# A four-layer graph and expert kernel: straight program in the grouped layer, other part sizes, another order in the scan

## Chip, cores and metric

One core of one Trainium2 chip runs the whole kernel in one launch. The metric is device time in microseconds, from the first to the last instruction and what lies around them; lower is better.

## What is computed

The reference takes `x` of 32 graphs x 256 nodes x 128 features and a weighted adjacency `adj` of 32 x 256 x 256, all float32. It goes through four pairs of layers. Each adds its output to `x` after a layer norm: a power graph layer and a gated expert layer (16 experts, two chosen per token); a grouped graph layer and an expert layer with one expert of 8 per token and a capacity; a recurrent graph layer and an expert layer with two of 8; graph attention and a slice layer, whose middle is a two-way scan over 64 slices per graph. The change touches three of these.

- **Grouped graph layer.** For five groups of the first 25 nodes: mask the adjacency (with self loops) to the group, take the degree of each row, and compute `relu(dinv * A * dinv * y @ W1 + b1)`, then the same with `W2` and `b2`. The five results are added with softmax weights.
- **Expert layers.** Each token goes to its best one or two experts; their outputs are added to `x` with the weight of the choice.
- **Scan.** For each pair of graphs: products of neighbouring slices faded by `exp` of summed decays form a matrix for each of 8 heads, this multiplies the inputs, a gate and an RMS norm follow, and a projection.

## The kernel before, in words

`x` stays in SBUF as 64 tiles of 128 x 128. The layers are stages that follow one another with a barrier between them. In a stage each engine has its own program, in order, and engines meet through semaphores; `done(n)` and `freed(n)` are the counts at which a result is there or a buffer is free.

`grouped_graph_block` (line 950) packs 25 nodes of four graphs into the 128 partitions, which makes 8 packs; a half is 4 packs. A loop over the five groups does on VectorE the masking of the adjacency (line 1097), on TensorE the degree product (1020), on VectorE and ScalarE its inverse root (1100 to 1105), the scaling of `y` (1106), and then for each half the products `spread` (1027), `hidden` (1034), `hidden_spread` (1043) and `out` (1052). VectorE finishes `hidden` in two passes (1110, 1116) and `out` in three (1122, 1125, 1127); ScalarE copies the others out of PSUM (1065, 1069). All groups share one masked adjacency and one scaled `y`, so a group starts when the one before it has ended. The layer norm of the first 25 nodes (1088, 1090) stands ahead of the loop and behind the wait for all loads (1077); the result is added to `x` at the end (1134, 1135).

`expert_block` (line 364) splits the 64 token tiles into three parts (line 352). For each part VectorE takes moments, normalises, picks experts (`choose`, from 720) and gives every token a row (`assign`, from 747). GpSimd then scatters the rows with one indirect DMA per tile and choice (511). When all three parts have their table of experts (792), TensorE, ScalarE and VectorE go through the expert tiles in a program written out tile by tile: 176 tiles with gates in the first layer ("glu"), 88 in the second ("top1"), 152 in the third ("top2"). SyncE loads two tiles of sorted rows at a time (477); the first load of a part waits for all its scatters (474). Once the tiles of a part are stored, GpSimd gathers its rows back (522), and VectorE adds them to `x` two tiles in three turns, from 4 tiles behind the end of that part on (909); what is left follows behind the last tile. The gather of part three can only start behind the last store. In top1 the rows are cleaned of NaN in groups of four (`guarded`, 841).

`scan_slices` (line 2466) has a turn for each of 16 pairs. In turn m it prepares the matrix of pair m+1, finishes y of pair m and projects pair m-1. VectorE's order is line 2655, then `matrix(m+1)` (2626 to 2650) with `gate_t(m-1)` within it, then the three steps of y (2666 to 2669) and line 2671. TensorE's order is `inputs(m+1)`, transposes of m-1 (2567), y of m (2574), output of m-1 (2581). ScalarE takes the `exp` of the decays (2596) and the copy of x (2598), then the sum of squares (2601) and, for the inverse root, `Ln` (2604) and `Exp` (2606), each with a table load. GpSimd multiplies the decays of later pairs (2534).

Of the kernel before, what the change touches and what calls it, by code (L numbers as in the profile page):

```python
# [17 lines left out]
AXX = mybir.AxisListType.X  # L18
# [333 lines left out]
PARTS = (24, 24, 16)  # L352
# [11 lines left out]
def expert_block(nc, core, name, w_up, w_down, gate_w, gate_b, b_up=None, b_down=None, top=2, capacity=None, guard=False, room=None, late=None):  # L364
# [10 lines left out]
    assert all(q % TURNS == 0 for q in Q) and QT * P <= ROWS_MAX  # L375
    with Stage(nc, name) as st:
# [81 lines left out]
        with st.block() as block:  # L458
# [67 lines left out]
            def _(pe):  # L526
# [61 lines left out]
                route(1, 3)  # L588
# [20 lines left out]
            def _(act):  # L609
# [41 lines left out]

                root_of(0, 0, STARTS[1])
                for n in range(4):
                    keep_y_t(n)
                root_of(1, STARTS[1], STARTS[2])
                for n in range(4, FIRST_GROUP[2]):
                    keep_y_t(n)
                exp_of(0)
                root_of(2, STARTS[2], TILES)
                for n in range(FIRST_GROUP[2], GROUPS_ROUTED):  # L660
                    keep_y_t(n)
                exp_of(1)
                exp_of(2)
# [21 lines left out]
            def _(dve):  # L685
# [213 lines left out]
                for n in range(QT):  # L899
# [8 lines left out]
                    for p in range(len(PARTS) - 1):  # L908
                        since = n - (Q0[p] + Q[p]) - 4
# [40 lines left out]
def grouped_graph_block(nc, core, adj_t, w1, b1, w2, b2, fusion_w, pair_mask, row_mask):  # L950


    G, HID = len(GROUPS), w1.shape[2]
    HC = HID // P
    HALF = PACKS // 2
    with Stage(nc, "groups") as st:
        a_t = st.sb("adj_t", [P, PACKS, P])
        a_g = st.sb("group_adj_t", [P, PACKS, P])
# [5 lines left out]
        b2_sb = st.sb("b2", [P, G * D])  # L964
        fuse = st.sb("fusion", [P, G])
        stat = st.sb("fusion_stat", [P, 2])
        deg = st.sb("degree", [P, PACKS])
        empty = st.sb("empty", [P, PACKS])
        dinv = st.sb("dinv", [P, PACKS])
        y = st.sb("y", [P, PACKS, D])  # L970
        ys = st.sb("y_scaled", [P, PACKS, D])
        quad0 = st.sb("quad0", [QUAD, PACKS, D])
        u_t = [st.sb(f"spread_t{h}", [P, HALF * P]) for h in range(2)]
        hid = [st.sb(f"hidden{h}", [P, HALF, HID]) for h in range(2)]
        v_t = [st.sb(f"hidden_spread_t{h}", [P, HALF * HC * P]) for h in range(2)]
# [3 lines left out]
        ps_u = st.ps("ps_spread", [P, 512])  # L979
# [3 lines left out]
        cleared, loaded, own, fuse_in, fuse_out = [st.sem(n) for n in ("cleared", "loaded", "vector_steps", "fusion_in", "fusion_exp")]  # L983
        a_ready, deg_ps, deg_ready, root_ready, ys_ready = [st.sem(n) for n in (
            "group_adj_ready", "degree_product", "degree_ready", "root_ready", "y_scaled_ready")]
        u_ps, u_ready, h_ps, h_ready, v_ps, v_ready, o_ps = [st.sem(n) for n in (
            "spread_product", "spread_ready", "hidden_product", "hidden_ready", "hidden_spread_product", "hidden_spread_ready", "out_product")]
        with st.block() as block:
            @block.gpsimd
            def _(pool):  # L990
                nc.gpsimd.memset(a_t[:], 0.0).then_inc(cleared, 1)
                nc.gpsimd.memset(fused[:], 0.0).then_inc(cleared, 1)

            LOADS = 7 + SHARING
            BEFORE = 6 + 2 * SHARING
            OWN = 4 + 2 + 1 + 2 * 3

            @block.sync
            def _(sp):
                def row(a, n):  # L1000
                    return a.rearrange("(a n) -> a n", a=1).to_broadcast([P, n])
                sp.dma_start(w1_sb[:].rearrange("p (g f) -> p g f", g=G), w1.rearrange("g d f -> d g f")).then_inc(loaded, 16)
                sp.dma_start(w2_sb[:].rearrange("p (g c f) -> p g c f", g=G, c=HC), w2.rearrange("g (c p) f -> p g c f", p=P)).then_inc(loaded, 16)
                sp.dma_start(b1_sb[:], row(b1.rearrange("g f -> (g f)"), G * HID)).then_inc(loaded, 16)
                sp.dma_start(b2_sb[:], row(b2.rearrange("g f -> (g f)"), G * D)).then_inc(loaded, 16)
                sp.dma_start(fuse[:], row(fusion_w, G)).then_inc(loaded, 16)
                sp.dma_start(masks[:], pair_mask.rearrange("g p n -> p g n")).then_inc(loaded, 16)
                sp.dma_start(rows[:], row_mask).then_inc(loaded, 16)
# [6 lines left out]
            def _(pe):  # L1015
                mm = nc.tensor.matmul
                with pe.Fori(0, G) as g:
                    pe.wait_ge(a_ready, g + 1)
                    for k in range(PACKS):
                        last = mm(ps_d[:, k:k + 1], a_g[:, k, :], core.ones[:, 0:1], start=True, stop=True)  # L1020
# [1832 lines left out]
```

## Time and profile before

| | before |
|---|---|
| median of 3 runs | 3301.26 us (3299.83 to 3301.75) |
| the profiled execution | 3299.04 us, span 3297.4 us |
| TensorE busy | 2527.4 us, 77% |
| VectorE busy | 1969.8 us, 60% |
| ScalarE busy | 1352.5 us, 41% |
| GpSimd busy | 882.2 us, 27% |
| mean granted TensorE clock | 0.866 of full |
| HBM traffic | 80 GB/s over the span |

The page's slices show which stage is on: each digit is the busy tenth of 82 us. No engine is full over the span, since each stage has another limit, so the stages are read one by one with windows and the timeline. Slices 8 and 9, in which the grouped layer lies, have DMA at 0 and PE at 5 and 6 tenths.

```profile
PE 2527.4 (77%) x17102; PEld 2145.4 (65%) x17102; DVE 1969.8 (60%) x7147; ACT 1352.5 (41%) x3993; POOL 882.2 (27%) x880
PE   5863999156579479999999759993762998958877
DVE  6675355343645868888888743543577982256523
PEclk9976999677679789999999669996875999968799
```

### The profile page before, as it was taken

The numbers are of one execution on the slowest core, as the hardware profiler recorded it, in microseconds if no ns is written. First come the engines' busy times: TensorE is split into PE (matmuls) and PEld (weight loads), VectorE is DVE, ScalarE is ACT, GpSimd is POOL, SyncE is SP. The second block draws the span as 40 slices with busy tenths as digits, with TensorE's granted clock in tenths as the row PEclk, the third lists the DMA queues.
The fourth block names the chain that finished last, engine by engine and source line by source line (L and its number), as shares of the span: only waits on it lengthen the run. The fifth ranks groups of instructions, "written<-read, shape, count | busy, mean of one in ns | idle before, by whom it ended". The sixth has DMA issues, their size and how long they took to land. (4 is left out here: it accounts for less than half of the span.)

```text
span 3297.4 us, 59314 instructions
## 1 busy us (share of the span) xinstructions
PE 2527.4 (77%) x17102; PEld 2145.4 (65%) x17102; DVE 1969.8 (60%) x7147; ACT 1352.5 (41%) x3993; POOL 882.2 (27%) x880
## 2 busy tenths in 40 slices
PE   5863999156579479999999759993762998958877
PEld 4653999145579467777777649992551774447777
DVE  6675355343645868888888743543577982256523
ACT  3422777111169442222222226662652662224433
POOL 0117755400073400000000176555432330032100
PEclk9976999677679789999999669996875999968799
DMA  4331444200424322233332223332110220000044
GB/s 129 122 124 69 136 120 118 80 0 0 110 90 114 93 80 101 102 120 120 123 136 75 65 75 115 110 106 69 49 30 17 96 102 30 0 16 0 0 128 131
DMA packets 249451, 271.82 MB, mean 82 GB/s; under 512 B 41332, under 2 KB 202100, under 8 KB 249204
## 3 DMA queue, kind: packets, MB, share of 16 engines
q1 hardware_dynamic: 227444, 222.67, 21.4%
q0 software_dynamic: 21760, 46.18, 4.6%
q8 instruction: 116, 1.90, 0.2%
q14 instruction: 131, 1.07, 0.1%
HBM read 183.81 MB, written 81.27 MB: 80 GB/s over the span
## 5 line engine op out<-in xcount | busy, mean ns | idle before, releaser
L644 ACT ACTIVATE top_hidden<-top_ps_up,top_b_up 128x128 f32<-128x128 f32 x960 | 274.9, 369 | 100.7 <-PE top_ps_up L573 94.7
L1512 PE MATMUL _scan_ps_reset_candidate<-x,ident 128*128 128x256 f32 (+1 forms) x822 | 260.8, 402 | 1.8 <-PEq L84 1.8
L573 PE MATMUL top_ps_up<-top_rows_t,top_w_up_here 128*128 128x128 f32 x1920 | 257.8, 278 | 0.8 <-ACT top_rows_t L627 0.6
L581 PE MATMUL top_ps_out<-top_w_down,top_hidden 128*128 x1920 | 253.5, 275 | 2.2 <-ACT top_hidden L644 1.4
L522 POOL DMA_INDIRECT top_rows_back<-sorted_out,top_slot x192 | 189.1, 985 | 205.3 <-DMA sorted_out<-top_out 123.0
L500 POOL IOTA top_expert_number_int<- 128x8 int32 x2 | 0.3, 138 | 902.0 <-POOLq L84 902.0
L573 PEld LDWEIGHTS top_ps_up<-top_rows_t,top_w_up_here 128*128 128x128 f32 x1920 | 237.0, 194 | 1.9 <-ACT top_rows_t L627 1.6
L581 PEld LDWEIGHTS top_ps_out<-top_w_down,top_hidden 128*128 128x128 f32 x1920 | 233.5, 192 | 2.9 <-issue 2.9
L813 DVE TENSOR_TENSOR top_out<-top_ps_out,top_b_down 128x128 f32<-128x128 f32 x240 | 69.5, 290 | 224.9 <-PE top_ps_out L581 223.7
L573 PE MATMUL glu_ps_up<-glu_rows_t,glu_w_up_here 128*128 128x128 f32 x1408 | 190.3, 278 | 5.3 <-DVE glu_hidden L803 2.8
L573 PEld LDWEIGHTS glu_ps_up<-glu_rows_t,glu_w_up_here 128*128 128x128 f32 x1408 | 172.3, 193 | 8.7 <-ACT glu_rows_t L627 4.8
L1626 ACT ACTIVATE recur_scan_reset<-_scan_ps_reset_candidate 128x32 f32<-128x32 f32 x256 | 50.6, 198 | 266.2 <-PE _scan_ps_reset_candidate L1512 266.2
L522 POOL DMA_INDIRECT glu_rows_back<-sorted_out,glu_slot x128 | 121.9, 952 | 106.6 <-DMA sorted_out<-glu_out 68.5
L511 POOL DMA_INDIRECT sorted_in<-glu_y,glu_slot x128 | 126.1, 985 | 83.7 <-DVE glu_slot L771 44.9
L511 POOL DMA_INDIRECT sorted_in<-top_y,top_slot x128 | 125.8, 983 | 77.3 <-issue 38.7
L803 DVE TENSOR_TENSOR glu_hidden<-glu_silu,glu_ps_up 128x256 f32<-128x256 f32 x176 | 73.3, 416 | 118.8 <-ACT glu_silu L639 117.4
L1512 PEld LDWEIGHTS _scan_ps_reset_candidate<-x,ident 128*128 128x128 f32 x822 | 127.0, 193 | 7.7 <-issue 6.5
L1512 PEld LDWEIGHTS _scan_ps_reset_candidate<-recur_scan_reset_sum,recur_scan_wh 128*128 128x128 f32 x512 | 76.1, 188 | 84.8 <-DVE recur_scan_reset_sum L1658 84.8
L261 PE MATMUL power_ps_c<-power_cur,power_a_t 128*128 128x128 f32 (+1 forms) x768 | 106.5, 287 | 25.4 <-DMA power_a_t<-in_adj_t 16.8
L1630 ACT ACTIVATE recur_scan_candidate<-_scan_ps_reset_candidate 128x32 f32<-128x32 f32 x256 | 50.6, 198 | 169.1 <-PE _scan_ps_reset_candidate L1512 169.1
L261 PEld LDWEIGHTS power_ps_c<-power_cur,power_a_t 128*128 128x128 f32 x768 | 92.5, 193 | 40.0 <-DMA power_a_t<-in_adj_t 22.5
L632 ACT COPY glu_w_up_here<-glu_w_up 128x512 f32 x176 | 109.3, 622 | 10.9 <-DVEq L792 10.6
(490 smaller groups left out, 6686.2 us busy)
## 6 DMA issues: line engine op xcount, KB each, us to landing
recur_adj_adj<-adj_band_scaled SPq DMA_DIRECT2D x32, 896.0 KB, 4.6
slice_weights<-make_sw SPq DMA_DIRECT2D x32, 512.0 KB, 2.6
spread_sw<-slice_weights SPq DMA_DIRECT2D x32, 512.0 KB, 3.6
recur_scan_push_adj<-in_push_adj SPq DMA_DIRECT2D x62, 256.0 KB
top_rows<-sorted_in SPq DMA_DIRECT2D x120, 128.0 KB
sorted_out<-top_out SPq DMA_DIRECT2D x120, 128.0 KB
recur_adj_adj<-in_far_adj SPq DMA_DIRECT2D x28, 512.0 KB, 4.0
sorted_in<-zeros SPq DMA_DIRECT2D x16, 720.0 KB
```

The costliest lines, as they stand in the source:

```text
L261: last = nc.tensor.matmul(ps_c[s][h][:, 0:width], a_t[s][:, m, h * P:(h + 1) * P], cur[s][:, m, 0:width], start=m == 0, stop=m == HALVES - 1)
L511: nc.gpsimd.indirect_dma_start(core.sorted_in, bass.IndirectOffsetOnAxis(ap=slot[:, k, t:t + 1], axis=0), y(t), None).then_inc(sent[p], 16)
L522: nc.gpsimd.indirect_dma_start(back[:, t % RING, k, :], None, core.sorted_out[0:(Q0[p] + Q[p]) * P, :], bass.IndirectOffsetOnAxis(ap=slot[ ...
L573: last = nc.tensor.matmul(ps_u[n % 2][:, c * P:(c + 1) * P], w_here[n % 2][:, c * P:(c + 1) * P], g_t[n % 2][:], start=True, stop=True)
L581: last = nc.tensor.matmul(ps_o[n % 2][:, 0:D], hid[n % 3][:, c * P:(c + 1) * P], wd[:, bass.ds(expert[n] * (HC * D) + c * D, D)], start=c ...
L632: nc.scalar.copy(w_here[n % 2][:], wu[:, bass.ds(expert[n] * UP, UP)]).then_inc(w_ready, 1)
L644: last = nc.scalar.activation(hid[n % 3][:, c * P:(c + 1) * P], ps_u[n % 2][:, c * P:(c + 1) * P], ACT.Relu, bias=bu[:, bass.ds(expert[n] ...
L803: v.tensor_tensor(hid[n % 3][:], silu[n % 2][:], ps_u[n % 2][:, HC * P:2 * HC * P], ALU.mult).then_inc(hid_ready, 1)
L813: v.tensor_tensor(o[m % 2][:, n % 2, :], ps_o[n % 2][:, 0:D], bd[:, bass.ds(expert[n] * D, D)], ALU.add).then_inc(o_ready, 1)
L1512: return nc.tensor.matmul(out, lhs, rhs, start=start, stop=stop, skip_group_check=True)
L1626: a(r[:], part[:, 0, :, u, :], ACT.Sigmoid).then_inc(r_ready, 1)
L1630: a(cand[:], part[:, 1, :, u, :], ACT.Tanh).then_inc(cand_ready, 1)
```

## The change

In the grouped layer the loop becomes a straight program over ten items (five groups x two halves). Two masked adjacencies, two scaled `y`, two PSUM tiles of `spread` let up to four items be under way. The masking moves to GpSimd; the degrees of all groups come from one set of eight products ahead of the items; the `relu` moves to ScalarE, which also scales; the softmax weights are folded into `dinv_fuse` and `b2`. The layer norm stands ahead of the waits for loads, of which there are now six semaphores in place of one.

In the expert layers the parts are 16, 28 and 20 tiles in place of 24, 24 and 16; the adding of part one starts 36, 12 or 26 tiles behind its end (glu, top1, top2) in place of 4; the count of part one stands after one group of part two, and ScalarE's order follows. In the diff, the loops over `s` are in turn TensorE's, ScalarE's and VectorE's, and the loop over `g` is GpSimd's.

In the scan, TensorE starts a turn with y of m, then transposes, then `inputs(m+1)`; VectorE does y of m ahead of `matrix(m+1)`, and the sums of decays get a semaphore of their own (`fb_ps`). `inputs` computes them first.

```diff
-PARTS = (24, 24, 16)
+PARTS = (16, 28, 20)
...
+    first_adds_after = 36 if gated else 26 if top == 2 else 12
...
-                route(1, 3)
+                route(1, 1)
...
-                        since = n - (Q0[p] + Q[p]) - 4
+                        since = n - (Q0[p] + Q[p]) - (4 if p else first_adds_after)
...
+                for g in range(G):
+                    if g >= 2:
+                        pool.wait_ge(v_ps, 2 * g - 2)
+                    nc.gpsimd.tensor_tensor(a_g[g % 2][:], a_t[:], masks[:, g:g + 1, :].to_broadcast([P, PACKS, P]), ALU.mult).then_inc(a_ready, 1)
...
-                with pe.Fori(0, G) as g:
...
+                for k in range(PACKS):
+                    last = mm(ps_d[:, k * G:(k + 1) * G], a_t[:, k, :], rows[:], start=True, stop=True)
+                last.then_inc(deg_ps, 1)
+                for s in range(-2, ITEMS + 1):
+                    if 0 <= s + 1 < ITEMS:
+                        hidden(s + 1)
+                    if 0 <= s < ITEMS:
+                        spread_hidden(s)
+                    if 0 <= s + 2 < ITEMS:
+                        spread(s + 2)
+                    if 0 <= s - 1 < ITEMS:
+                        outward(s - 1)
...
+                for s in range(-2, ITEMS):
+                    if 0 <= s + 1 < ITEMS:
+                        positive(s + 1)
+                    if 0 <= s + 2 < ITEMS:
+                        act.wait_ge(u_ps, s + 3)
+                        nc.scalar.copy(u_t[s % 2][:], ps_u[s % 2][:]).then_inc(u_ready, 1)
+                    if 0 <= s < ITEMS:
+                        act.wait_ge(v_ps, s + 1)
+                        for j in range(2):
+                            last = nc.scalar.copy(v_t[s % 2][:, j * 512:(j + 1) * 512], ps_v[j][:])
...
+                for s in range(-1, ITEMS + 2):
+                    if 0 <= s - 2 < ITEMS:
+                        outward(s - 2)
+                    if 0 <= s + 1 < ITEMS:
+                        hidden(s + 1)
+                    if s >= 1 and s % 2 and (s + 3) // 2 < G:
+                        scale_y((s + 3) // 2)
+                    if s - 2 >= ITEMS - 2:
...
```

The new `outward` of VectorE is four `scalar_tensor_tensor` (out of PSUM) and one into `fused`; the new `hidden` is the four of line 1110. At the end each half is added to `x` by itself. In the scan:

```diff
                 def turn(m, s, inside):
-                    if inside(1):
-                        inputs(m + 1, 1 - s)
-                    if inside(-1):
...
                     if inside(0):
                         pe.wait_ge(mat_ready, done(m))
...
+                    if inside(-1):
+                        pe.wait_ge(ygs_ready, done(m - 1))
...
+                    if inside(1):
+                        inputs(m + 1, 1 - s)
...
                 def turn(m, s, inside):
+                    if inside(0):
+                        act.wait_ge(yg_ready, done(m))
+                        nc.scalar.activation(sq[:], yg[s][:], ACT.Square, accum_out=ss[s][:]).then_inc(ss_ready, 1)
                     if inside(1):
...
                         v.tensor_tensor(yg[s][:], yg[s][:], z[:, m, :], ALU.mult).then_inc(yg_ready, 1)
+                        mine.end()
+                    if inside(-1):
+                        gate_t(m - 1, 1 - s)
+                    if inside(0):
                         dve.wait_ge(ss_ready, done(m))
                         v.tensor_scalar(ss[s][:], ss[s][:], 1.0 / INNER, 1e-5, ALU.mult, ALU.add).then_inc(ms_ready, 1)
-                        mine.end()
+                    if inside(1):
+                        matrix(m + 1, 1 - s)
```

## Rows read from the trace of the kernel before

**Rows 1.** Windows, the grouped layer (us, busy time and count by engine, clock, DMA).

```profile
643.00:855.00 212.00, 111.74 (x560) 98.89 (x560) 87.43 (x204) 25.55 (x42) 1.84 (x2) 0.70 0.04 13
```

**Rows 2.** Timeline of the grouped layer: opening, first group, last addition (start, length, what).

```profile
656.75 0.16 DVE L1078 TENSOR_REDUCE groups_fusion_stat<-groups_fusion 128x1 f32<-128x5 f32 x1 [13.30 <-DMA groups_adj_t<-in_adj_t]
...
669.76 1.23 DVE L1097 TENSOR_TENSOR groups_group_adj_t<-groups_adj_t,groups_pair_mask 128x1024 f32<-128x1024 f32 x1 [0.24 <-DVE groups_y L1090]
...
677.08 2.08 PE L1027 MATMUL groups_ps_spread<-groups_group_adj_t,groups_y_scaled 128*128 128x128 f32 x8 [2.47 <-DVE groups_y_scaled L1106]
...
687.71 3.75 PE L1034 MATMUL groups_ps_hidden<-groups_w,groups_spread_t 128*128 x8 [3.14 <-DVE groups_hidden L1116]
...
697.58 1.95 PE L1052 MATMUL groups_ps_out<-groups_w,groups_hidden_spread_t 128*128 x16
...
706.07 1.23 DVE L1097 TENSOR_TENSOR groups_group_adj_t<-groups_adj_t,groups_pair_mask 128x1024 f32<-128x1024 f32 x1 [0.63 <-DVE groups_fused L1127]
...
853.96 1.21 DVE L1135 TENSOR_TENSOR x<-x,groups_quad 32x1024 f32<-32x1024 f32 x1
```

**Rows 3.** Groups of instructions by line, grouped layer (busy us, mean ns, idle before).

```profile
L1110 DVE SCALAR_TENSOR_TENSOR groups_hidden<-groups_ps_hidden,groups_dinv,groups_b 128x256 f32<-128x256 f32 x40 | 16.6, 477 | 58.9 <-PE groups_ps_hidden L1034 58.9
...
L1122 DVE SCALAR_TENSOR_TENSOR groups_out<-groups_ps_out,groups_dinv,groups_b 128x128 f32<-128x128 f32 x40 | 11.3, 344 | 27.8 <-PE groups_ps_out L1052 27.8
L1069 ACT COPY groups_hidden_spread_t<-groups_ps_hidden_spread 128x512 f32<-128x512 f32 x20 | 10.7, 589 | 67.9 <-PE groups_ps_hidden_spread L1043 67.9
```

**Rows 4.** Windows, the stretch of the first group in which the clock is full.

```profile
693.90:707.50 13.60, 6.58 (x55) 6.04 (x54) 6.34 (x16) 3.43 (x5) 0.00 (x0) 1.00 0.01 2
```

**Rows 5.** Timeline of glu: slots of part one, last table, first rows, last gathers.

```profile
243.31 0.19 DVE L771 TENSOR_SCALAR glu_slot<-glu_slot_float 128x48 uint32<-128x48 f32 x1
...
293.53 0.18 DVE L791 TENSOR_SCALAR glu_expert_of_tile<-glu_tile_expert 1x48 uint32<-1x48 f32 x1
...
311.04 0.69 PE L565 MATMUL glu_ps_rows<-ident,glu_rows 128*128 128x128 f32 x2 [25.50 <-DMA glu_rows<-sorted_in]
...
597.92 0.95 POOL L522 DMA_INDIRECT glu_rows_back<-sorted_out,glu_slot  x1 [16.81 <-DMA sorted_out<-glu_out]
...
636.86 0.95 POOL L522 DMA_INDIRECT glu_rows_back<-sorted_out,glu_slot  x1 [0.30 <-issue]
```

**Rows 6.** Timeline of top1 and top2: first rows, last table, two guarded additions.

```profile
939.73 0.66 PE L565 MATMUL top_ps_rows<-ident,top_rows 128*128 128x128 f32 x2 [7.44 <-DVEq L792]
...
1131.82 0.69 DVE L861 TENSOR_TENSOR x<-x,top_safe 128x512 f32<-128x512 f32 x1
...
1138.96 0.69 DVE L861 TENSOR_TENSOR x<-x,top_safe 128x512 f32<-128x512 f32 x1
...
1925.01 0.17 DVE L791 TENSOR_SCALAR top_expert_of_tile<-top_tile_expert 1x40 uint32<-1x40 f32 x1
...
1949.40 0.69 PE L565 MATMUL top_ps_rows<-ident,top_rows 128*128 128x128 f32 x2 [29.92 <-DMA top_rows<-sorted_in]
```

**Rows 7.** Scan: windows of two neighbouring turns, and its timeline.

```profile
2989.00:3001.60 12.60, 12.04 (x64) 11.46 (x65) 8.10 (x18) 5.69 (x11) 0.00 (x0) 0.65 0.00 0
3001.60:3016.10 14.50, 11.04 (x77) 8.90 (x75) 9.22 (x17) 5.68 (x11) 6.69 (x8) 0.96 0.00 0
...
2936.53 0.49 DVE L2655 TENSOR_SCALAR scan_yg<-scan_yg,scan_sum_square 128x512 f32<-128x512 f32 x1 [2.88 <-ACT scan_sum_square L2606]
...
3003.46 1.90 PE L2574 MATMUL scan_ps_y<-scan_x,scan_matrix 128*128 128x64 f32 x16
...
3004.66 2.49 DVE L2639 TENSOR_TENSOR scan_fade<-scan_fade,scan_cb 128x512 f32<-128x512 f32 x2
...
3018.41 1.28 DVE L2639 TENSOR_TENSOR scan_fade<-scan_fade,scan_cb 128x512 f32<-128x512 f32 x2
...
3134.01 0.48 DVE L2655 TENSOR_SCALAR scan_yg<-scan_yg,scan_sum_square 128x512 f32<-128x512 f32 x1 [2.88 <-ACT scan_sum_square L2606]
```

**Rows 8.** The page's costliest groups, a product of the straight expert program.

```profile
L573 PE MATMUL top_ps_up<-top_rows_t,top_w_up_here 128*128 128x128 f32 x1920 | 257.8, 278 | 0.8 <-ACT top_rows_t L627 0.6
```

More of the change, by code:

```diff
@@ new lines, in spread @@
+                def spread(n):
+                    g, h = divmod(n, 2)
+                    if h == 0:
+                        pe.wait_ge(a_ready, g + 1)
+                        pe.wait_ge(ys_ready, g + 1)
+                    if n >= 2:
+                        pe.wait_ge(u_ready, n - 1)
+                    for k in range(HALF):
+                        last = mm(ps_u[n % 2][:, k * P:(k + 1) * P], ys[g % 2][:, h * HALF + k, :], a_g[g % 2][:, h * HALF + k, :], start=True, stop=True)
+                    last.then_inc(u_ps, 1)
@@ new lines, in hidden @@
+                def hidden(n):
+                    g = n // 2
+                    if n == 0:
+                        pe.wait_ge(in_here, 32)
+                    else:
+                        pe.wait_ge(h_sum, 2 * n)
+                    pe.wait_ge(u_ready, n + 1)
+                    for k in range(HALF):
+                        last = mm(ps_h[k // 2][:, k % 2 * HID:(k % 2 + 1) * HID], u_t[n % 2][:, k * P:(k + 1) * P],
+                                  w1_sb[:, g * HID:(g + 1) * HID], start=True, stop=True)
+                    last.then_inc(h_ps, 1)
@@ new lines, in spread_hidden @@
+                def spread_hidden(n):
+                    g, h = divmod(n, 2)
+                    if n >= 1:
+                        pe.wait_ge(v_ready, n)
+                    pe.wait_ge(h_ready, n + 1)
+                    for k in range(HALF):
+                        for c in range(HC):
+                            last = mm(ps_v[k // 2][:, (k % 2 * HC + c) * P:(k % 2 * HC + c + 1) * P],
+                                      hid[n % 2][:, k, c * P:(c + 1) * P], a_g[g % 2][:, h * HALF + k, :], start=True, stop=True)
+                    last.then_inc(v_ps, 1)
@@ new lines, in outward @@
+                def outward(n):
+                    g, h = divmod(n, 2)
+                    dve.wait_ge(o_ps, n + 1)
+                    for k in range(HALF):
+                        last = v.scalar_tensor_tensor(out[:, k, :], ps_o[:, k * D:(k + 1) * D], dinv_fuse[:, h * HALF + k, g:g + 1],
+                                                      b2_sb[:, g, :], ALU.mult, ALU.add)
+                    last.then_inc(o_taken, 1)
+                    dve.wait_ge(o_taken, n + 1)
+                    part = fused[:, h * HALF:(h + 1) * HALF, :]
+                    if g == 0:
+                        mine.step(v.tensor_scalar(part, out[:], 0.0, None, ALU.max))
+                    else:
+                        mine.step(v.scalar_tensor_tensor(part, out[:], 0.0, part, ALU.max, ALU.add))
@@ L2623, in gate_t, with matrix @@
                                     ALU.mult).then_inc(g_ready, 1)
[L2625 removed]
+                def matrix(m, s):
                     mine = Own(dve, matrix_steps, m, 5)
[L2627 removed]
+                    dve.wait_ge(fb_ps, done(m))
                     for q in range(2):
```

291 lines of the change are left out of this document (133 added, 158 removed).

## The prediction, made before the changed kernel was run

> **What bounds the kernel now.** I read the windows by stage first, then the timeline of each stage that the diff touches. In the grouped layer no engine is full: TensorE works 112 of 212 us, VectorE 87, and half of TensorE's clock is missing part of the time [rows 1]. The timeline says why. Group one runs from 669.76 to 706.07, 36.3 us, and each step in it waits for the one before on another engine; the next group begins when the last is added [rows 2]. Ahead of the first group VectorE waits 13.3 us for the last of the loads and then has 13 us of work, most of it the layer norm, which needs none of them [rows 2]. So this stage is a chain, 677.1 (first `spread`) to 855.2 (end of the last addition).
>
> In glu the first rows reach TensorE at 311.0 although the last table was there at 293.7: it waits for the load that waits for part one's 48 scatters. In top2 it is the same, 1949.4 against 1925.2; in top1 it is not, there TensorE waits for the table alone [rows 5, 6]. Behind the last tile GpSimd sends 32 gathers, one per 1.256 us (38.94 us for 31 steps) [rows 5].
>
> In the scan two turns alternate, 12.6 and 14.5 us. VectorE works 8.1 and 9.2 of them, and 2.88 us of its idle time is before line 2655, where ScalarE's table loads stand in its chain [rows 7].
>
> **Grouped layer, opening.** The eight ops of layer norm, as wide as line 1097's and so of 1.23 us each [rows 2], move into the wait for loads: 9.8 us. The adjacency is now loaded third of all, behind two tiny loads, and no longer behind 2.6 MB of weights. VectorE starts at 645 and has norm and softmax done at about 656.3, the addition of the self loops at 657.5. From the end of the mask at 671.0 to the first `spread` at 677.1 it was 6.1 us for degree, root and scaling [rows 2]; that stays, with five columns in place of one. First `spread` at 663.9 (0.3 for the new waits) in place of 677.1, so 13 us earlier. If the adjacency comes late the gain here is 10, if all goes well 14.
>
> **Grouped layer, items.** TensorE per item: `out` 16 instructions in 1.95 us at the full clock [rows 2, 4], `hidden_spread` the same number and size, so 1.95; `hidden` 3.75 and `spread` 2.08 at the half clock [rows 2], so 1.9 and 1.05 at the full one (estimates, halves). Sum 6.85 us, or 13.5 at the half clock. VectorE per item: 4 x 0.415 for line 1110 (16.6 / 40), 4 x 0.28 for line 1122 (11.3 / 40) [rows 3], one addition of 512 columns, 0.69 as line 861's [rows 6], half a scaling of 1.23 [rows 2]: 4.1 us. ScalarE: two copies of 0.59, one more for `spread`, four `relu` of about 0.4 [rows 3], 3.4 us. GpSimd masks once in two items. With four items under way the slowest engine sets the pace, so TensorE does, and being nearly always busy it should hold the full clock.
>
> The sum: first `spread` 663.9; the first two items fill the pipe, partly at the half clock, until the third item's `hidden` at about 681; eight steps of 6.85 are 55, to 736; the last `hidden_spread` and the `out` of item nine 3.9, to 740. Then VectorE has 12 us of its own: two items of 1.9 and two halves of additions of 4.2 (the eight ops of before took 7.9 us with two halves in one). End at 752; I add 2 us for waits between engines, 754 against 855.2: 101 us saved. Bounds: all at the full clock and no waits, 106; if TensorE stays at the half clock for all eight steps, 8 x 6.65 = 53 less, so 48. I take the full clock, since this engine's own stretch in the first group, 13.6 us long with TensorE half busy, already had it [rows 4].
>
> **What the masking on GpSimd costs.** Five multiplications of 1024 columns leave VectorE (6 us), and meet VectorE's ops with two SBUF inputs. The scan shows that price: two fades take 2.49 us with GpSimd at work and 1.28 without [rows 7]. Six us of slack per item hide it on both engines. A late mask would hold `spread` and all that is queued behind it on TensorE, `out` among them, but `spread_hidden` of the item that frees the buffer stands a whole item ahead.
>
> **Expert layers.** VectorE's routing work is the same in sum, so the last table stays where it is. Part one is now 16 tiles: its slots are there some 6 us before 243.5 (four tiles less to normalise and ops a third narrower; [rows 5] has the present time), 32 scatters of the gathers' 1.26 to 1.3 us, so they have landed at about 281 and the table at 293.7 ends last. First rows at 294.3 + 1 for ScalarE's copies of weights, 295.3 against 311.0: 15.7 us saved. The tiles themselves keep their pace: the same 176, and 44 tiles are added between them where it was 48. Behind the end, 20 tiles are gathered in place of 16, 8 x 1.256 = 10.0 us more. The later start of adding costs nothing: the ring of 8 tiles is full then. Sum for glu -6.
>
> top2: 1949.4 becomes about 1926 (table at 1925.2, copies 0.8), 23.4 saved, tail 10.0 more, -13. The scatters of part one end at about 1922; those of part two (56) at about 1995, and its first rows are wanted behind 40 tiles of about 1.9 us, about 2008: 13 us of cover; with that cover gone all loads and stores queued on SyncE would wait too. top1: the table already ends last, so nothing is saved at the front. Its tail adds groups of four tiles 7.14 us apart [rows 6] and gets one more: +7. The three layers: -12. Bounds: -5, if pace is lost to the denser second part, to -17.
>
> **Scan.** In the new turn ScalarE's `Ln` and `Exp` for m run while VectorE makes the matrix of m+1, so the 2.88 us before line 2655 go. What is late next is VectorE itself: 9.2 us of work with GpSimd beside it [rows 7]. Waits that stay: y's product takes 1.90 [rows 7] from the moment the matrix is ready, of which 1.35 are covered by lines 2634, 2655 and 2666, so 0.6; the fades (two `exp` of 512 columns, 0.59 each as line 1069's [rows 3], behind `fb_ps`; the ops on `near` run beside them) 0.5; some fourteen hand-overs of 0.05 to 0.1, 1.2. Sum 11.6 us a turn. TensorE has about 10.0 us of work at the full clock in it, idle for less than 2, so it should hold it. Before: from 2936.53 to 3134.01 are 15 turns of 13.17 [rows 7]. 15 x 1.57 = 23.5; the first turn is not chained behind a norm (about 6.5 us), and the last norm comes 7.5 us after its matrix in place of a turn (4). Sum 34. Bounds: no contention at all, 10.4 us a turn, 52; no gain per turn, 10.
>
> **The sum:** -101 - 12 - 34 = -147, against the profiled execution 3299.04 - 147 = 3152. The median of the runs is 2.2 us above that execution, so 3154. About 0.2%, 6.6 us, is what a measurement of this kernel can tell from no change.
>
> **Rivals.**
>
> *Half clock in the grouped layer.* Each item's hand-overs leave gaps, and the clock falls as it does now in every group. For it: 0.70 as the mean now [rows 1]. Against it: TensorE would be near 100% busy even then. Price 53: 3207. Chance 6%.
>
> *Items don't overlap.* Each engine's queue is in order; if `hidden(s+1)` waits for a sum that waits for `out`, an item takes its own chain of about 17 us, and the stage keeps its length but for the opening. Price 88: 3242. I followed the order on all four engines and found every wait met half an item ahead. Chance 4%.
>
> *The scan gains little, GpSimd takes it.* x of m+1 now comes just before VectorE's longest stretch, and GpSimd's work for a later pair starts there in every turn; now the work for two pairs (6.69 us) falls into one turn and none into the next [rows 7]. If VectorE is held for all 3.35 us of a pair, not for 1.2, a turn is 11.6 + 2.15 = 13.8 and the scan saves nothing per turn: 15 x 2.15 = 32, 3186. For it: the turn with GpSimd in it is 1.9 us longer than the other [rows 7]; against it, that same turn shows VectorE only 1.1 busier. Chance 15%. The Trainium skill's page SBUF — State Buffer, section Who interferes with whom, says the pair of ports is an exclusive lock and a VectorE op with two SBUF inputs contends with a GpSimd op that reads; the trace agrees that it costs, 2.49 against 1.28.
>
> *The experts' front gain is not there.* The first load goes early, but then waits on part two's scatters or SyncE's queue: 39 us lost, 3193. Chance 8%; the cover is 13 us.
>
> *Slower than before.* The straight program of the grouped layer starves its sequencers for code: what was one body of 112 products is now 496 in a row. It decides from 147 / 10 = 15 us per item on, so that an item takes as long as 22 and the stage over 240 us; at 16 us it would be 3301 + 9 + some, 3310. Against it: the expert tiles are straight programs too, and their products follow one another at 278 ns with 0.8 us of idle time in 1920 [rows 8]. Chance 2%. By the Trainium skill's page Runtime: NRT & Kernel Launch, section Instruction fetch mechanics, sequential code is fetched ahead and it is a branch that stalls; those tiles agree.
>
> **Chances.** The forecast 62% (its own range 3138 to 3172), scan 15, front 8, half clock 6, no overlap 4, slower 2; 3 are left for faster than 3138 or mixtures. All but the slower one end below 3290. So faster 0.96, same 0.01, slower 0.03. The range takes the forecast, the scan and the front rival: 3130 to 3195.
>
> **What would show it.** Grouped layer: first `spread` near 664, `out` products 6.9 us apart, windows with clock 1.00 from about 680, the last addition before 760. If they stand 13 apart the clock failed; if 17, the overlap. glu: first rows right behind the last table with a VectorE releaser, and 40 gathers behind the last store; top1's last addition 7 us later in its stage. Scan: line 2655 with no idle time and its instances 11.6 us apart, clock 1.00 throughout. The forecast is wrong if the total is outside 3130 to 3195, and its reasons are wrong if the grouped layer gives under 80 or the scan under 15.

## The result, and the profile after

The changed kernel takes 3165.25 us (median of 3 runs, 3160.56 to 3167.16) where the kernel before takes 3301.26: 0.9586 of it, with an interval of 0.9564 to 0.9608. That is 136 us less. It is 11 us above the forecast of 3154 and inside its range of 3130 to 3195. The sum was near; two of its three terms were not, and each of the three lies outside the bounds that the prediction had set for it. Run again with the last experiments, the changed kernel took 3166.54 (0.9599 [0.9581, 0.9616]).

The page after, its busy times and slices of 79 us:

```profile
PE 2491.0 (79%) x17038; PEld 2111.7 (67%) x17038; DVE 1962.1 (62%) x7084; ACT 1365.0 (43%) x4025; POOL 911.8 (29%) x884
PE   5866999275895699999998699954636979768877
DVE  5676456357348788888888734444686963257623
PEclk9975999686797899999998599977777999868899
```

VectorE has 8 us less to do of 1970 and TensorE 36 less of 2527, yet the span is 134 shorter: what went is idle time. The slices are too coarse for more, so the stages are cut by their first and last instructions. Length in us, in the profiled executions:

| stage | before | after | difference | forecast |
|---|---|---|---|---|
| glu | 444.6 | 432.0 | -12.6 | -6 |
| grouped layer | 210.2 | 103.1 | -107.1 | -101 |
| top1 | 293.9 | 295.5 | +1.6 | +7 |
| top2 | 443.3 | 430.3 | -13.0 | -13 |
| scan | 245.8 | 243.9 | -1.9 | -34 |
| all others | | | about -1 | 0 |

The grouped layer gave a little more than forecast, the expert layers twice as much (-24 for -12), and the scan almost nothing.

**Grouped layer.** Windows of the changed kernel: all of the stage, and its steady part (us, then busy time and count of PE, PEld, DVE, ACT and POOL, then clock, DMA share and GB/s, as in [rows 1]).

```profile
633.50:737.00 103.50, 71.40 (x496) 67.16 (x496) 63.60 (x134) 35.16 (x74) 15.45 (x6) 0.83 0.09 27
672.00:731.00 59.00, 53.25 (x418) 51.17 (x417) 37.79 (x92) 26.13 (x57) 9.85 (x3) 1.00 0.00 1
```

Against [rows 1] TensorE's busy share rises from 53% to 90% in the second line, and the granted clock from 0.70 to 1.00: it stays at the 2.4 GHz level from 666.8 to 731.7. The timeline of the same kernel, one item and the ends:

```profile
653.44 2.05 PE L1038 MATMUL groups_ps_spread<-groups_group_adj_t,groups_y_scaled 128*128 128x128 f32 x8 [3.79 <-DVE groups_y_scaled L1133]
...
682.92 1.89 PE L1049 MATMUL groups_ps_hidden<-groups_w,groups_spread_t 128*128 128x256 f32 x8
...
684.65 1.95 PE L1060 MATMUL groups_ps_hidden_spread<-groups_group_adj_t,groups_hidden 128*128 128x128 f32 x16
...
686.44 1.06 PE L1038 MATMUL groups_ps_spread<-groups_group_adj_t,groups_y_scaled 128*128 128x128 f32 x8
...
687.33 1.95 PE L1073 MATMUL groups_ps_out<-groups_w,groups_hidden_spread_t 128*128 128x128 f32 x16
...
689.12 1.89 PE L1049 MATMUL groups_ps_hidden<-groups_w,groups_spread_t 128*128 128x256 f32 x8
...
735.91 0.68 DVE L1204 TENSOR_TENSOR x<-x,groups_quad 32x512 f32<-32x512 f32 x1
```

Read the starts, not the lengths. From one `hidden` to the next it is 6.20 us (689.12 - 682.92), although the lengths of `hidden`, `hidden_spread`, `spread` and `out` add up to 6.85: each kind starts before the one ahead of it has ended in the record. None of the five lines in the middle carries an idle time, so TensorE does not wait within an item. (Its last product ends at 726.8; what is left of the second window is VectorE's.) The first `spread` is 19.9 us behind the start of the stage (633.5); before it was 32.1 (677.08 behind 645.0).

**Experts.** Timeline of the changed kernel, glu: last table, first rows, the first gather behind the last store and the last gather.

```profile
293.74 0.18 DVE L796 TENSOR_SCALAR glu_expert_of_tile<-glu_tile_expert 1x56 uint32<-1x56 f32 x1
...
294.71 0.66 PE L566 MATMUL glu_ps_rows<-ident,glu_rows 128*128 128x128 f32 x2 [9.83 <-DVEq L797]
...
576.46 0.95 POOL L523 DMA_INDIRECT glu_rows_back<-sorted_out,glu_slot  x1 [19.14 <-DMA sorted_out<-glu_out]
...
625.42 0.95 POOL L523 DMA_INDIRECT glu_rows_back<-sorted_out,glu_slot  x1 [0.30 <-issue]
```

The first rows come 1.0 us behind the table and are released by VectorE's queue; in [rows 5] they came 17.5 behind it and were released by the load. From the first to the last gather it is 48.96 us for 39 steps, in place of 38.94 for 31. The same for all three layers, in us, cut at the last table, the first output of a tile and the last one; the tail goes on to the end of the stage, some 3 us behind the last addition:

| | routing | to first output | tiles | tail |
|---|---|---|---|---|
| glu before | 94.8 | 23.6 | 277.9 | 48.2 |
| glu after | 93.9 | 8.7 | 271.2 | 58.1 |
| top1 before | 75.8 | 8.9 | 168.5 | 40.7 |
| top1 after | 71.2 | 9.1 | 167.5 | 47.7 |
| top2 before | 79.6 | 30.8 | 284.5 | 48.3 |
| top2 after | 76.6 | 10.6 | 284.6 | 58.5 |

(The second column holds the first tile's own way to its output, 7 to 8 us, as well as the wait for its rows.)

**Scan.** Windows of the changed kernel: two neighbouring turns, and the last two in which GpSimd has nothing left.

```profile
2887.00:2900.80 13.80, 11.17 (x70) 8.91 (x71) 9.98 (x19) 5.95 (x10) 4.38 (x4) 0.88 0.00 0
2900.80:2915.70 14.90, 14.57 (x71) 11.77 (x71) 9.96 (x19) 5.56 (x10) 4.62 (x4) 0.66 0.00 0
2970.50:2990.80 20.30, 19.19 (x141) 16.32 (x141) 15.88 (x35) 12.05 (x21) 0.00 (x0) 1.00 0.00 0
```

Line 2725 (2655 before) no longer waits for ScalarE, as was intended, but it comes every 13.8 us (mean of eleven turns behind the first; the forecast was 11.6, and before it was 13.17 over all fifteen and 13.5 over the same eleven). Without GpSimd the turn is 10.2 us and the clock 1.00. The timeline of one turn of the changed kernel:

```profile
2889.67 0.79 PE L2619 MATMUL scan_ps_cb<-scan_c_t,scan_xbc 64*128 64x128 f32 x2
...
2890.40 2.06 PE L2621 MATMUL scan_ps_forward<-scan_decay_part,scan_row_mask 128*128 128x512 f32 x2
...
2893.35 0.22 DVE L2702 TENSOR_TENSOR scan_cb<-scan_ps_cb,scan_col_mask 64x63 f32<-64x63 f32 x1 [1.82 <-PE scan_ps_backward L2621]
...
2894.54 1.81 DVE L2707 TENSOR_TENSOR scan_fade<-scan_fade,scan_cb 128x512 f32<-128x512 f32 x2 [0.46 <-ACT scan_fade L2668]
...
2895.77 2.92 POOL L2603 TENSOR_TENSOR scan_decay_part<-mix_decay,scan_col_mask 128x512 f32<-128x512 f32 x2
...
2896.49 2.75 DVE L2710 TENSOR_TENSOR scan_fade<-scan_fade,mix_dt 128x512 f32<-128x512 f32 x2
...
2900.80 2.11 PE L2636 MATMUL scan_ps_y<-scan_x,scan_matrix 128*128 128x64 f32 x16 [2.64 <-DVE scan_matrix L2716]
```

GpSimd starts its two multiplications while VectorE makes the fades, and these take 2.75 us in place of 1.28. TensorE waits 2.64 us for the matrix that follows and starts y at 2900.80, then the clock falls to its lower level (0.50 in 2902.6 to 2912.7, and in 2888.9 to 2892.3 in the turn shown). The sums take longer at that level, and VectorE waits 1.82 us for them. The turn in which TensorE is "busier" (14.57 of 14.90) is the slower one: it has the same 71 products, at a clock of 0.66.

### The profile page after: what moved, and what is told of

The parts are those of the page before. It is cut to its first block and busy times, and to the rows that moved or that the text cites. A ratio compares the mean times of both kernels' runs of the same rounds, so it can differ in the third digit from the quotient of the medians.

```text
span 3163.0 us, 59006 instructions
## 1 busy us (share of the span) xinstructions
PE 2491.0 (79%) x17038; PEld 2111.7 (67%) x17038; DVE 1962.1 (62%) x7084; ACT 1365.0 (43%) x4025; POOL 911.8 (29%) x884
## 3 DMA queue, kind: packets, MB, share of 16 engines
q8 instruction: 119, 1.95, 0.3%
## 5 line engine op out<-in xcount | busy, mean ns | idle before, releaser
L512 POOL DMA_INDIRECT sorted_in<-top_y,top_slot x128 | 126.7, 990 | 73.4 <-issue 38.7
L261 PEld LDWEIGHTS power_ps_c<-power_cur,power_a_t 128*128 128x128 f32 x768 | 92.6, 193 | 40.8 <-DMA power_a_t<-in_adj_t 23.4
L633 ACT COPY glu_w_up_here<-glu_w_up 128x512 f32 x176 | 109.4, 622 | 12.2 <-DVEq L797 11.9
```

What stands on the lines that cost most here:

```text
L261: last = nc.tensor.matmul(ps_c[s][h][:, 0:width], a_t[s][:, m, h * P:(h + 1) * P], cur[s][:, m, 0:width], start=m == 0, stop=m == HALVES - 1)
L512: nc.gpsimd.indirect_dma_start(core.sorted_in, bass.IndirectOffsetOnAxis(ap=slot[:, k, t:t + 1], axis=0), y(t), None).then_inc(sent[p], 16)
L633: nc.scalar.copy(w_here[n % 2][:], wu[:, bass.ds(expert[n] * UP, UP)]).then_inc(w_ready, 1)
```

## The experiments

Each kernel is the changed one with one edit. E1, E4, E5, E6 share one chip, E2, E3, E7, E8 a second, E9, E10, E11 and the second run of the changed kernel a third. So ratios to the kernel before are compared across chips, and times within one.

### E1: the scan as it was

`scan_slices` of before, all else changed.

```diff
+                    if inside(1):
+                        inputs(m + 1, 1 - s)
+                    if inside(-1):
+                        pe.wait_ge(ygs_ready, done(m - 1))
...
                     if inside(0):
...
-                    if inside(1):
-                        inputs(m + 1, 1 - s)
```

> The scan as before, the rest as changed. The profiles put the scan stage at 245.8 us before and 243.9 after, so if the stage windows tell the whole of it, this stands within 5 us of the changed kernel (about 3167). If the new order had gained the 34 us forecast and something else in the change had cost them, this would be about 3199.

3176.71 us, 0.9619 [0.9603, 0.9635], against 0.9586 and 0.9599 of the changed kernel. The new order of the scan is worth 7 to 11 us by the ratios, 2 by the stage's length, and the intervals touch; the forecast 34 us are excluded.

### E4: GpSimd starts later, behind the matrix

```diff
                         pool.wait_ge(x_ps, freed(m))
+                        pool.wait_ge(mat_ready, freed(m))
```

The same work, held back until VectorE's fades are done.

> GpSimd's work for a later pair (line 2603 and its copies) waits also for the matrix, so it falls to the start of a turn, beside y. Theory A (GpSimd beside VectorE's fades is the first cause, the idle time it gives TensorE lets the clock fall, and that is the second): the fades take 1.3 us a pair of ops again, a turn goes from 13.8 to 10.5 to 11.5, clock 1.00 in the steady turns, total 3130 or so. Theory B (the clock falls by itself, since TensorE has too little to do in a turn of this order): the fades are short, but the half-clock stretches stay, a turn 11.8 to 12.5, total 3140 to 3150. Theory C (contention only moves to y's ops): a turn stays over 13, total within 10 us of 3165.

3127.01 us (3118.28 to 3128.35), 0.9463 [0.9446, 0.9481]: 41 to 45 us less than the changed kernel by the ratios, and the best version of all. Windows of this kernel, one turn and thirteen of them:

```profile
2829.90:2840.10 10.20, 9.62 (x70) 8.19 (x70) 8.91 (x17) 5.90 (x11) 3.90 (x4) 1.00 0.01 2
2820.00:2955.00 135.00, 127.15 (x930) 108.42 (x929) 115.39 (x224) 77.02 (x130) 46.65 (x48) 1.00 0.00 0
```

GpSimd does the same four instructions in a turn (3.90 us in place of 4.38 to 4.62), and the turn is 10.2 us. Its timeline:

```profile
2840.21 1.99 PE L2637 MATMUL scan_ps_y<-scan_x,scan_matrix 128*128 128x64 f32 x16 [0.65 <-DVE scan_matrix L2717]
2840.58 1.21 DVE L2732 TENSOR_TENSOR scan_yg<-scan_x,scan_fcd 128x512 f32<-128x512 f32 x1
2841.21 2.48 POOL L2604 TENSOR_TENSOR scan_decay_part<-mix_decay,scan_col_mask 128x512 f32<-128x512 f32 x2
...
2846.20 1.29 DVE L2708 TENSOR_TENSOR scan_fade<-scan_fade,scan_cb 128x512 f32<-128x512 f32 x2 [0.35 <-ACT scan_fade L2669]
2847.63 1.29 DVE L2711 TENSOR_TENSOR scan_fade<-scan_fade,mix_dt 128x512 f32<-128x512 f32 x2
```

The contention has not gone (line 2732 takes 1.21 us where the changed kernel's line 2731 takes 0.69). Most of it has moved to where VectorE would wait for y's product anyway. TensorE's wait ahead of y falls from 2.64 to 0.65 us, and the clock holds; half clock is granted for 11.3 us of the 155 between first and last norm (62.5 of 196 in the changed kernel). The stage takes 198.9 us in place of 243.9.

### E5: GpSimd starts behind y

```diff
+                        pool.wait_ge(yg_ready, freed(m))
```

> As the last, but GpSimd waits for y of the pair (yg_ready) and so starts 3.5 us later in the turn, beside VectorE's ops that read PSUM. Theory A: better than behind the matrix if y's ops with two SBUF inputs pay there, worse if its end still meets the first fade: a turn between 10.3 and 11.5, total 3125 to 3140. Theory B: 11.8 to 12.5. Theory C: over 13.

3133.13 us, 0.9486 [0.9471, 0.95]. Turns of 10.7 to 10.8 us, two of 11.8; the stage takes 205.7. A later start does the same in kind and is a little worse.

### E6: the multiplications taken out of the turns

They are made for the first two pairs only, ahead of the loop, so later pairs use old decays; the copies of x stay where they were.

```diff
+                for s in range(2):
+                    for k in range(2):
+                        g.tensor_tensor(part[s][k][:], decay[:, s, k * HEADS:(k + 1) * HEADS].unsqueeze(2).to_broadcast([P, HEADS, SLICES]),
...
-                        for k in range(2):
-                            g.tensor_tensor(part[s][k][:], decay[:, m, k * HEADS:(k + 1) * HEADS].unsqueeze(2).to_broadcast([P, HEADS, SLICES]),
```

> GpSimd multiplies the decays of the first two pairs only and later pairs use them again (that part of the computation is left out); its copies stay. Theory A: the last turns of the changed kernel, which have no GpSimd work, show 10.2 us with the clock at 1.00, so a turn is 10.2 to 10.8 here, 15 turns of 3.2 us less, total near 3117. Theory B: 11.8 or more with the clock still falling in each turn. If a turn stays at 13 or more, neither GpSimd nor what follows from it is the cause.

3133.34 us, 0.9492 [0.9469, 0.9516]; turns of 10.7 to 10.8 us and three of 12.4. With that work gone from beside the fades the kernel gains 31 to 35 us by the ratios, so GpSimd's work there is a cause. But leaving out two thirds of it (1.5 us of copies a turn are left of 4.4 to 4.6) is no better than moving all of it, as E4 does. The copies still begin beside the fades, and TensorE waits 1.10 us ahead of y. I had expected turns of 10.2 to 10.8 throughout and about 3117.

### E7: TensorE's idle time filled

Twelve transposes whose results nobody uses, at the end of each turn of TensorE.

```diff
+                    if inside(1):
+                        for _ in range(12):
+                            nc.tensor.transpose(ps_g[:, 0:P], core.ident[:], core.ident[:])
```

> TensorE does 12 transposes more at the end of each turn of the scan, into a PSUM tile that is free then; their results are not used. They fill 1.8 of the 2.6 us for which it is idle. If the half-clock stretches follow from that idle time, the clock stays at 1.00 in the steady turns and a turn goes from 13.8 to 12.0 to 12.5: what is left above 10.2 is then GpSimd's contention. If the clock is not the point, a turn stays at 13.8 or gets longer by what the transposes overrun.

3160.34 us, 0.9574 [0.9559, 0.9588], 4 to 8 us less than the changed kernel by the ratios, with intervals that overlap. It parts the two costs. Windows of this kernel, one turn at the full clock, and its fades in that turn:

```profile
2900.00:2912.00 12.00, 10.92 (x85) 9.44 (x84) 9.69 (x18) 5.95 (x11) 4.13 (x5) 1.00 0.00 0
```

```profile
2896.89 1.84 DVE L2710 TENSOR_TENSOR scan_fade<-scan_fade,scan_cb 128x512 f32<-128x512 f32 x2 [0.46 <-ACT scan_fade L2671]
...
2898.87 2.75 DVE L2713 TENSOR_TENSOR scan_fade<-scan_fade,mix_dt 128x512 f32<-128x512 f32 x2
```

With a full clock and the contention as it was, a turn takes 12.2 us. The changed kernel has such turns too, among its longer ones: 2861.0 to 2873.2, with a clock of 1.00. So of the 3.6 us between the changed kernel's 13.8 and E4's 10.2, contention is 2.0 and the lower clock that follows from it 1.6. The other turns stay at 13 to 15 us with 34.1 us of half clock, so filling the gap is no way to mend it.

### E2: the grouped layer as it was

> The grouped layer as before, the rest as changed. The stage is 107 us shorter in the profile of the changed kernel (from 645.0 to 855.2 before, 633.5 to 737 after). If nothing of it is given back elsewhere the total is 3272; if the stages around it gained or lost by it, it differs by more than 5 us from that.

`grouped_graph_block` of before in the changed kernel:

```diff
-        a_g = [st.sb(f"group_adj_t{j}", [P, PACKS, P]) for j in range(2)]
+        a_g = st.sb("group_adj_t", [P, PACKS, P])
```

(and so on through the block). 3270.1 us, 0.9913 [0.9898, 0.9928]: 0.0314 to 0.0327 more than the changed kernel, 104 to 108 us. The layer's gain is its own and depends on nothing else in the change.

### E3: the parts and their order as they were

```diff
-PARTS = (16, 28, 20)
+PARTS = (24, 24, 16)
...
-    first_adds_after = 36 if gated else 26 if top == 2 else 12
```

> The expert layers as before (parts of 24, 24, 16, adding 4 tiles behind, the count after three groups), the rest as changed. The stage windows give 12.5 (glu), 13.1 (top2) and 1.9 us (top1 with the recurrent layer): 3165 + 27 = 3192 if that is the parts alone. The forecast said 12 in all: 3177.

3196.75 us, 0.9686 [0.9669, 0.9702]: 29 to 33 us more than the changed kernel. My sum had 12 for this. The edit also puts back the count and ScalarE's order in the routing, so it takes three things together.

### E8: adding starts at 4 tiles behind part one

```diff
-    first_adds_after = 36 if gated else 26 if top == 2 else 12
+    first_adds_after = 4
```

> Adding of part one starts 4 tiles behind its end again in all three expert layers, the parts stay 16, 28, 20. Theory D (in glu the tiles between gained 6.7 us because VectorE no longer waits for a gather while its out holds TensorE up): glu's tiles take 5 to 12 us longer and VectorE shows waits for rows back in part one; top1 and top2 lose too where GpSimd is still scattering when the adding should begin, 10 us or more each. Rival (the later start is worth nothing, the fewer tiles added between are all of it): within 3 us of the changed kernel.

3240.19 us, 0.9816 [0.9803, 0.983]: 72 to 76 us more than the changed kernel by the ratios. The tiles take 307.2 us in glu (271.2) and 322.5 in top2 (284.6); top1 loses 3. VectorE's waits during glu's tiles, first of the changed kernel (302.6 to 573.8), then of E8 (301.2 to 608.4; us in all, times, longest):

```profile
DVE glu_hidden L808 <- ACT glu_silu L640: 114.3, 132, 2.0
DVE x L822 <- DMA glu_rows_back<-sorted_out,glu_slot: 14.9, 16, 2.4
```

```profile
DVE glu_hidden L808 <- ACT glu_silu L640: 101.8, 123, 2.2
DVE x L822 <- DMA glu_rows_back<-sorted_out,glu_slot: 63.6, 30, 30.3
```

The two lines together are 36.2 us more, and the tiles take 36.0 more. In it is one wait of 30.3 us for the rows of the first gather: GpSimd is still scattering parts two and three until 405, and its gathers stand behind that. VectorE's queue is in order, so the next tiles' work waits with it, and TensorE too. Window of E8 across that wait:

```profile
380.00:410.00 30.00, 1.26 (x12) 1.02 (x10) 0.78 (x3) 1.80 (x5) 22.99 (x24) 0.57 0.16 59
```

### E9: parts of 16, 32, 16

```diff
-PARTS = (16, 28, 20)
+PARTS = (16, 32, 16)
```

> Parts of 16, 32, 16. Theory E (the tail costs 2 x 1.256 us per tile of part three in glu and top2 and 7.1 us per four in top1, and the front needs only a small part one): tails 10, 10 and 7 us shorter, fronts as now, total about 3138. Rival F (part two's 64 scatters, 81 us, are now late for its first load): in glu and top2 TensorE waits at tile 48 and 40 for up to 10 us, and in glu three tiles of part two are added behind the end: total 3150 to 3165.

3182.76 us, 0.9651 [0.9622, 0.9681], 16 more than the changed kernel beside it. glu gains 5 (tail 48.4 in place of 58.1), as hoped. top2 loses 10: its tiles take 294.6, since SyncE waits for part two's scatters, which the changed kernel does not in this stretch. Waits of this kernel, SyncE in 1805 to 1910:

```profile
SPq L478 <- DMA sorted_in<-top_y,top_slot: 70.8, 2, 61.1
```

And a cost that neither theory had: in top1 and top2 the guarded additions that part three leaves behind the end are in groups of four, now seven groups where there were six, so top1's tail is 52.3 us (47.7) and top2's 55.7, a gain of 3 where glu has 10. The three stages add up to 11 of the 16.

### E10: E4 and E9 together

```diff
-PARTS = (16, 28, 20)
+PARTS = (16, 32, 16)
...
+                        pool.wait_ge(mat_ready, freed(m))
```

> The same parts with GpSimd's work in the scan behind the matrix, as in e4. The two lie in other stages: the sum of both gains, 38 us from e4 and what the parts alone give. Under theory E about 3100, under F 3112 to 3127.

3135.21 us, 0.9498 [0.9482, 0.9513]. The scan takes 198.8, as in E4, and the parts lose as in E9. Both effects add, and E4 alone stays the best.

### E11: the count of part one as late as before

```diff
-                route(1, 1)
+                route(1, 3)
...
-                keep(second - 2, second + 1)
+                keep(second - 2, second + 3)
```

> The count of part one stands after three groups of part two again, ScalarE's order with it, all else as changed. Theory G (top1's and top2's last table came 4.7 and 3.1 us sooner because of the earlier count, behind which VectorE waited 3.98 us in top1): the tables are about that much later again, total 5 to 9 us more than the changed kernel. Rival: the tables come sooner because part one is smaller, and nothing moves by over 2 us.

3169.95 us, 0.9605 [0.9589, 0.9621], the same as the changed kernel (0.9599). Routing takes 71.5 and 76.6 us in top1 and top2, as in the changed kernel (71.2 and 76.6). So the theory that the earlier count shortened the routing falls. The edit moves ScalarE's `exp` of part one by two groups only; before, it stood behind all groups of part two.

## Why the prediction came out as it did

**Grouped layer: the mechanism held, the item was mis-sized.** Opening: 12.1 us saved for 13. Clock: full from 666.8 on, as taken. Overlap: no wait on TensorE in an item. Size: the step "Sum 6.85 us" added the lengths of four runs of products, and they overlap at their ends, so that an item takes 6.2. Eight steps of 0.66 less are 5.3 us, and that is nearly all of the 6 between -101 and -107. The first `spread` came 1 us later than worked out, and the 2 us added for waits between engines were not needed. The "six us of slack per item" for GpSimd's masks was a slip: 6.85 less VectorE's 4.1 is 2.75 an item, 5.5 for the two that a mask serves. It did no harm, as a mask takes 3.25 to 3.27 us there and TensorE did not wait. The rival of starved sequencers falls: 418 of the products run in 59 us with the engine busy for 53.25 of them, and the engine has ended 4 us before that window does. By the Trainium skill's page Runtime: NRT & Kernel Launch, section Instruction fetch mechanics, sequential code is fetched ahead of its execution; the trace agrees.

**Experts: the front and the tail as worked out, the rest not.** First output in glu 15.8 us earlier (94.8 + 23.6 against 93.9 + 8.7) for 15.7; its tail 9.9 longer for 10.0. In top2 23.2 and 10.2 for 23.4 and 10.0, though there the table came 3.0 earlier than I took it, and the first rows then still waited for their load. In top1 the tail is 7.0 longer for 7.14. Two terms that the sum put at nothing were wrong, and 11 of the 12 us by which it missed are in them: 4.6 in top1's routing and 6.7 in glu's tiles. In glu and top2 the earlier table changed nothing, as the first output came when it was forecast.

- "The last table stays where it is": routing is 0.9, 4.6 and 3.0 us shorter. E3, with parts and order of before, has 96.0, 76.4 and 79.5; E9 has 95.3, 73.4 and 78.3 with the same first part; E11 excludes the count. So the sizes of the parts matter (E9 changes nothing else); ScalarE's order of its `exp`, which only E3 puts back, may matter too and was not tried alone. Where the time was lost shows in VectorE's waits in top1's routing, first before, then after:

```profile
DVE top_place L751 <- PE top_ps_out L559: 6.6, 3, 4.0
DVE top_best L780 <- ACT top_wide L621: 2.4, 1, 2.4
```

```profile
DVE top_place L756 <- PE top_ps_out L560: 4.1, 3, 1.7
```

  The waits for the count products are 2.5 us shorter in sum and the one for ScalarE's `exp` is gone, 4.9 of these together, less a new one of 0.7 for logits, for 4.6 saved. VectorE's work is the same in sum, but I had not asked where it stands idle within the routing. How the 4.6 divide between sizes and ScalarE's order is not shown.
- "The tiles themselves keep their pace": glu's take 271.2 in place of 277.9, top2's the same as before. VectorE's waits for gathered rows during glu's tiles, of the kernel before (317.3 to 595.2):

```profile
DVE x L817 <- DMA glu_rows_back<-sorted_out,glu_slot: 39.5, 39, 2.0
```

  In the changed kernel they are 14.9 us in 16 waits (the line under E8), while VectorE waits 18.7 more for ScalarE's `silu`: 5.9 less in sum, for 6.7 saved. That is where the time went. What made the waits fewer is not settled between the later start and the four tiles less that are added there: E9 has the late start and adds 46 tiles, against 44 here and 48 before, and it waits 25.1 us for rows and needs 274.8. The forecast had counted those tiles only where they came back, behind the end.

"The later start of adding costs nothing" held, and was too small a sentence: E8 shows that with these parts the late start is what keeps over 70 us away. The forecast put it at nothing without seeing what it guards against.

**Scan: this step failed.** The forecast had "VectorE itself: 9.2 us of work with GpSimd beside it", 11.6 a turn; the rival "GpSimd takes it" had 13.8, and 13.8 it was. I gave it 15%. What was wrong is one term, and what followed from it. I took 1.2 us of contention a turn, from the fades of [rows 7] with GpSimd at work in one turn of two. There GpSimd's first copy fell ahead of the fades, and only the first two of these ran beside it. In the new order all of a pair's work falls beside the fades and the matrix in every turn, and the cost is 2.0 (E7 against E4). GpSimd and the second fade in the kernel before:

```profile
3003.44 0.72 POOL L2532 COPY scan_xbc<-mix_xbc_t 128x640 f32 x1 [14.46 <-PE scan_ps_x L2557]
3004.12 2.49 POOL L2534 TENSOR_TENSOR scan_decay_part<-mix_decay,scan_col_mask 128x512 f32<-128x512 f32 x2
...
3007.30 1.29 DVE L2642 TENSOR_TENSOR scan_fade<-scan_fade,mix_dt 128x512 f32<-128x512 f32 x2
```

With the matrix late TensorE waits 2.64 us ahead of y, the clock does not hold in most turns, and "so it should hold it" cost another 1.6: 11.6 + 0.8 + 1.6 = 14.0, 0.2 above what was measured. The rival's own account, VectorE held for all 3.35 us, was thus right in its place and total, and too large in its part by 1.35 us; the clock made up the difference. What stood in its way, "that same turn shows VectorE only 1.1 busier", was read from a turn in which one pair's work began ahead of the fades and the other pair's behind all of them.

By the Trainium skill's page SBUF — State Buffer, section Who interferes with whom, an op of VectorE with two SBUF inputs contends with a GpSimd instruction that reads SBUF. The trace agrees, with 2.75 us against 1.28 to 1.29 for two fades; and E4 shows that moving that instruction by half a turn takes nearly all of its price away (2.48 us of multiplications still fall beside line 2732, in a turn of 10.2).

With that work moved, the order does what the prediction wanted of it: turns of 10.2 (it had 10.4 without contention), and a stage of 198.9 us, 47 less than before.

Why is the stage still 1.9 us shorter with turns of 13.8? Turn by turn against the kernel before, the first is 3.7 us longer and the next eleven lose 3.0 together. The last three, with GpSimd done, take 10.2, 10.2 and 7.3, 8.5 less than before.

**The whole.** -107 - 24 - 2 - 1 = -134 in the profile, where the forecast had -101 - 12 - 34 = -147. The misses of +32 in the scan, -6 in the groups and -12 in the experts cancel in part. Each term is outside its own bounds: 107 for at most 106, 24 for at most 17, 2 for at least 10. So that the total is in the range is luck, and no sign that the reasons were right. By the prediction's own measure, a scan under 15 us, that part of its reasons was wrong.

## What to carry to other kernels

When an order of work is turned, draw anew what the helper engine does beside the longest stretch of the engine that sets the pace; a term measured under the old order does not carry over. If the helper has slack, a wait that moves it under a stretch in which the main engine waits anyway costs one line, and gave 41 to 45 us here. A stage in which TensorE is just short of busy should be costed at both clock levels, since a small new wait can tip it.

## What was not expected of the hardware

- Two multiplications of 128 x 512 on VectorE, both inputs in SBUF, take 1.28 to 1.29 us alone and 2.75 beside a like one on GpSimd, whose two take 2.92 there and 2.48 in E4. So VectorE is neither held for the whole of GpSimd's work nor left alone.
- An idle stretch of 2.6 us a turn went with a granted clock of 0.66 to 0.88 in turns of 13.8 and 14.9 us, but with 1.00 in the turn of 12.2 from 2861.0 on, in which TensorE is idle for as long (busy 9.56 of 12.20). One of 0.65 us in a turn of 10.2 went with 1.00 for 135 us on end.
- 16 products of 128 x 128 take 1.95 us in the record and let the next kind start after 1.79.
